# The order of steps in four engine programs, written anew

**Profile.** One profiled execution on the slowest core, in us unless ns is written; L12 is line 12 of the kernel. 1 busy time (PEld: TensorE's weight loads), 2 busy tenths in 40 slices (PEclk: granted clock), 3 DMA queues, 4 the chain that ended last, 5 costly groups with the idle time before them and its releaser, 6 DMA issues.

```text
span 151.0 us, 3041 instructions; the slowest of 8 cores (148.3 to 151.0 us)
## 1 busy us (share of the span) xinstructions
PE 132.8 (88%) x977; PEld 104.6 (69%) x977; DVE 104.3 (69%) x299; ACT 95.1 (63%) x222; POOL 72.9 (48%) x117
## 2 busy tenths in 40 slices
PE   7759959999799969979999998899899999788780
PEld 7539845544453528837969997899889999758670
DVE  2265499989994994995866759999635855934252
ACT  4595506888389946977786674475689768034350
POOL 7423076989575750874356646186415820300201
PEclk9995699999999999999999999999999999999999
DMA  4799633452850000000000000000000000000000
GB/s 80 166 269 265 189 68 109 106 117 102 181 177 4 0 0 0 0 4 0 0 0 4 2 2 4 0 0 0 0 4 0 0 0 7 2 17 4 0 0 17
DMA packets 4127, 7.19 MB, mean 48 GB/s; under 512 B 720, under 2 KB 1936, under 8 KB 4112
## 3 DMA queue, kind: packets, MB, share of 16 engines
q1 hardware_dynamic: 4112, 7.00, 17.7%
HBM read 6.87 MB, written 0.13 MB: 46 GB/s over the span
## 4 chain that ended last, share of the span: by engine, by line
PE 54%; DVE 28%; issue 9%; ACT 3%; DMA 2%; POOL 1%; SPq 1%; POOLq 0%; DVEq 0%
PE ps L681 10%; PE ps L683 8%; PE ps L682 8%; DVE negmax L1036 6%; PE ps L731 5%; PE ps L757 4%; PE ps L770 3%; PE ps L729 3%; DVE hid L1128 2%; DMA const<-in_const 2%; DVE max_parts L1046 2%; PE ps L836 2%; PE ps L709 2%; DVE xres L992 2%; DVE stats L981 1%
## 5 line engine op out<-in xcount | busy, mean ns | idle before, releaser
L483 POOL TENSOR_TENSOR hid_lo<-hid,hid_hi 128x256 fp32r<-128x256 f32 x39 | 28.4, 738 | 29.2 <-ACT hid_hi L594 20.7
L1036 DVE TENSOR_REDUCE negmax<-ps 128x1 f32<-128x512 f32 (+3 forms) x44 | 25.6, 633 | 5.0 <-PE ps L731 5.0
L681 PE MATMUL ps<-x_hi,up_hi 128*128 128x256 f32 x88 | 26.3, 299 | 0.7 <-DVE hid L1128 0.4
L533 ACT ACTIVATE work<-ps 128x512 f32<-128x512 f32 x40 | 22.6, 596 | 4.5 <-PE ps L757 4.1
L683 PE MATMUL ps<-x_hi,up_lo 128*128 128x256 f32 x88 | 24.8, 282 | 0.0
L682 PE MATMUL ps<-x_lo,up_hi 128*128 128x256 f32 x88 | 24.7, 281 | 0.0
L586 ACT ACTIVATE tanh<-ps 128x256 f32<-128x256 f32 x44 | 16.7, 382 | 10.2 <-PE ps L683 8.2
L731 PE MATMUL ps<-kstack,qstack 128*128 128x128 f32 (+3 forms) x64 | 21.5, 420 | 0.0
L461 POOL TENSOR_TENSOR ln_root<-ln_var,power 128x1 f32<-128x1 f32 (+1 forms) x12 | 7.2, 602 | 26.8 <-DVE ln_var L988 26.3
L594 ACT ACTIVATE hid_hi<-hid 128x256 fp32r<-128x256 f32 x39 | 15.8, 416 | 4.7 <-DVE hid L1128 4.1
L456 POOL TENSOR_TENSOR up_lo<-raw,up_hi 128x640 fp32r<-128x640 f32 (+1 forms) x8 | 13.4, 1693 | 10.6 <-ACT up_hi L527 10.6
(11 more groups left out here) (164 smaller groups left out, 271.9 us busy)
## 6 DMA issues: line engine op xcount, KB each, us to landing
raw<-in_up SPq DMA_DIRECT2D x4, 384.0 KB, 5.9
raw<-in_up SPq DMA_DIRECT2D x4, 320.0 KB, 4.7
raw<-in_down SPq DMA_DIRECT2D x2, 384.0 KB, 6.4
raw<-in_down SPq DMA_DIRECT2D x2, 320.0 KB, 5.1
f<-in_f SPq DMA_DIRECT2D x2, 256.0 KB, 5.2
raw<-in_mask SPq DMA_DIRECT2D x1, 384.0 KB, 3.1
down_last<-in_down SPq DMA_DIRECT2D x1, 384.0 KB, 5.9
xT<-in_xT SPq DMA_DIRECT2D x2, 128.0 KB, 2.9
```

The costliest lines, as they stand in the source:

```text
L483: gp.tensor_tensor(hid_lo[:, i % N_HID, :], hid[:, i % N_HID, :], hid_hi[:, i % N_HID, :].bitcast(FP32), ALU.subtract).then_inc(pool_hidlo, 1)
L533: sc.activation(work[:, n % NU, :], ps[:, EXACT_BANKS[n], :], ACT.Exp, scale=SCALE0).then_inc(act_exp, 1)
L681: mm(dst, hi, vhi, start=start, stop=False, skip_group_check=True)
L1036: ve.tensor_reduce(negmax[:, t, g0:g0 + hn, h], ps[:, MAX_BANKS[j], 0:hn * n].rearrange("p (g n) -> p g n", g=hn), axis=AX.X, op=ALU.max, ...
```

**Starting point.**

| | before |
|---|---|
| time, median of 3 runs | 151.99 us (151.17 to 153.19) |
| span of the profiled execution, slowest core | 151.0 us (cores 148.3 to 151.0) |
| TensorE busy with matmuls | 132.8 us, 88% |
| VectorE busy | 104.3 us, 69% |
| ScalarE busy | 95.1 us, 63% |
| GpSimd busy | 72.9 us, 48% |
| median granted clock of the two dies | 0.981 and 0.994 |

**Computes.**

```python
x = layernorm(x + attn0(x))   # 16 query heads of 8, 4 key heads, causal softmax, inner layernorm, Wo
x = layernorm(x + moe(x))     # top 2 of 4 open experts, hidden width 704:
                              # h = silu(x @ w1[e]) * (x @ w3[e]); y = sum(cw[e] * (h @ w2[e]))
x = layernorm(x + attn1(x))   # one head: q, k of width 64, causal softmax, values of width 128
x = layernorm(x + ffn1(x))    # hidden = x @ W1 + b1; q = hidden + phase * imag * 0.1, with
                              # imag = w_imag * sin(theta + 0.1 * hidden); relu(q) @ W2 + b2
```

**Patch.** Only the four strings of steps change. Every step that an engine had, it still has, once and with the same waits inside; no step moves to another engine, and the number of `warm` matmuls and of everything else is the same. The diff, cut:

```diff
 PE_ORDER = """
-    stack_in:5-7 values_in:0 max_scores:0-2 stack_in:8-9 max_scores:3-8 max_rows:0 max_scores:9-12 unit:0-1
-    max_scores:13 unit:2 max_scores:14 unit:3 max_scores:15 max_rows:1 max_scores:16-17 unit:4-5 max_scores:18-19
-    unit:6 values:0 unit:7 max_scores:20 unit:8 max_scores:21 heads_back:0 unit:9 max_scores:22 unit:10 max_scores:23
-    unit:11 max_scores:24-28 values:1 max_scores:29 values:2 max_rows:3 max_scores:30-31 heads_back:1 unit:12-13
-    max_scores:32-33 unit:14 max_scores:34 unit:15 max_scores:35 unit:16-17 max_scores:36 unit:18 max_scores:37
-    unit:19 values:3 unit:20 values:4 z_turn:0 unit:21 max_scores:38-39 unit:22 project:0 unit:23 max_scores:40-41
-    unit:24 max_scores:42 unit:25 values:5 unit:26 max_scores:43 unit:27 x1_turn:0 values:6 up:0 weights1:0 up:1
-    max_rows:2 heads_back:3 up:2 unit:28 gate:0 unit:29-30 up:3 unit:31 down:0 unit:32 up:4 unit:33-34 values:7
-    unit:35 z_turn:1 down:1 unit:36 up:5-6 values:8 down:2 up:7-8 down:3 unit:37-38 project:1 up:9 unit:39 up:10
-    down:4 values:9 down:5 up:11 heads_back:2 down:6-7 y_turn:0 down:8 up:12 down:9-10 up:13 z_turn:2 down:11 up:14
-    project:2 up:15 down:12-13 y_turn:1 down:14 up:16-17 down:15 x1_turn:1 down:16 up:18-19 down:17 x1_turn:2 up:20
-    down:18-19 up:21 gate:1 down:20-21 y_turn:2 down:22 up:22-23 down:23 up:24 y_turn:3 up:25-26 down:24 up:27 down:25
-    up:28 down:26 up:29 down:27 up:30-31 x2_turn:0 own_turn:0 up:32 values1:0 queries1:0 masks1:0 up:33 scores1:0
-    down:28-29 up:34 y_turn:4 down:30-32 up:35-36 down:33-34 probs1_turn:0 up:37 attend1:0 up:38 down:35 up:39
-    y_turn:5 up:40 x3_turn:0 down:36 up:41 down:37 ffn_up:0 down:38-41 up:42-43 down:42-43 y_turn:6 down:44-47
-    masks1:1 ffn_down:0 warm:22 own_turn:1 x2_turn:1 queries1:1 values1:1 scores1:1 warm:19 probs1_turn:1 warm:9
-    attend1:1 warm:25 x3_turn:1 warm:3 ffn_up:1 warm:47 ffn_down:1
+    stack_in:5-7 max_scores:0-4 stack_in:8-9 max_scores:5-8 max_rows:0 max_scores:9-11 unit:0-1 values_in:0
+    max_scores:12-13 unit:2 max_scores:14 unit:3 max_scores:15 max_rows:1 max_scores:16-18 unit:4-5 values:0
+    max_scores:19-20 unit:6-7 max_scores:21 heads_back:0 max_scores:22 unit:8 max_scores:23 unit:9 max_scores:24-26
+    unit:10-11 max_scores:27-28 values:1-2 max_scores:29 max_rows:3 max_scores:30 heads_back:1 max_scores:31 unit:12
+    max_scores:32 unit:13 max_scores:33 unit:14-15 max_scores:34-36 unit:16 max_scores:37 unit:17 max_scores:38
+    z_turn:0 unit:18 max_scores:39 unit:19 max_scores:40 project:0 unit:20 max_scores:41-43 unit:21-22 values:3
+    unit:23-24 x1_turn:0 values:4 unit:25 up:0 unit:26 up:1 unit:27 weights1:0 values:5-6 max_rows:2 heads_back:3 up:2
+    unit:28 gate:0 unit:29-30 up:3 unit:31 down:0 unit:32 up:4 unit:33 down:1 unit:34 up:5 unit:35 up:6 z_turn:1
+    down:2 unit:36-37 down:3 up:7 unit:38 up:8 unit:39 project:1 down:4 up:9 values:7-9 down:5 up:10 heads_back:2
+    up:11 y_turn:0 down:6-7 up:12 down:8-9 up:13-14 down:10 z_turn:2 up:15-16 project:2 down:11 up:17-18 y_turn:1
+    down:12 up:19 down:13-14 x1_turn:1 up:20-21 x1_turn:2 down:15-17 up:22-24 gate:1 down:18 up:25 y_turn:2 down:19-21
+    up:26-27 down:22-23 up:28-29 y_turn:3 down:24-25 up:30-32 down:26 own_turn:0 down:27 x2_turn:0 down:28 queries1:0
+    down:29 masks1:0 scores1:0 up:33 y_turn:4 down:30-31 up:34-35 probs1_turn:0 down:32 values1:0 down:33-35 up:36-38
+    attend1:0 up:39-40 down:36-38 y_turn:5 up:41 x3_turn:0 up:42 ffn_up:0 down:39-41 up:43 down:42-45 y_turn:6
+    down:46-47 ffn_down:0 warm:22 own_turn:1 x2_turn:1 queries1:1 masks1:1 scores1:1 values1:1 warm:19 probs1_turn:1
+    warm:9 attend1:1 warm:25 x3_turn:1 warm:3 ffn_up:1 warm:47 ffn_down:1
 """
 """
...
-    stack:0-6 values_out:0 stack:7 maxima:0-2 stack:8 maxima:3-4 parts:0 maxima:5-8 stack:9 maxima:9-11 parts:1
-    maxima:12-21 divide:0 maxima:22-27 parts:3 maxima:28-31 divide:1 z_variance:0 maxima:32-36 z_out:0 maxima:37-39
-    residual:0 maxima:40-41 x1_out:0 maxima:42-43 parts:2 x1_low:0 hidden:0-1 divide:3 z_variance:1 hidden:2
...
-    z_variance:2 y_sum:0 hidden:11 z_out:2 hidden:12-13 residual:2 hidden:14-15 y_sum:1 x1_out:2 hidden:16-17 x1_low:1
-    hidden:18-19 x1_low:2 picks:0 hidden:20 angles:0 logits_out:1 hidden:21 choose:1 y_sum:2 hidden:22-23 y_sum:3
...
-    hidden:31-32 queries1_out:0 hidden:33 maxima1:0 y_sum:4 hidden:34 probs1_out:0 hidden:35-36 residual3:0
-    hidden:37-38 x3_out:0 y_sum:5 hidden:39-41 wrap:0-1 activate:0-1 hidden:42 y_sum:6 hidden:43 y_sum:7 x2_variance:1
-    residual4:0 x2_out:1 own_rows:1 y_out_rows:0 own_turned:1 queries1_out:1 maxima1:1 probs1_out:1 residual3:1
-    x3_out:1 wrap:2-3 activate:2-3 residual4:1 y_out_rows:1
+    stack:0-7 maxima:0-4 stack:8 parts:0 stack:9 maxima:5-11 parts:1 maxima:12-14 values_out:0 maxima:15-24 divide:0
+    maxima:25-27 parts:3 maxima:28-30 divide:1 z_variance:0 maxima:31-34 z_out:0 maxima:35-39 residual:0 maxima:40-41
+    x1_out:0 maxima:42-43 x1_low:0 parts:2 picks:0 hidden:0-1 divide:3 z_variance:1 logits_out:0 hidden:2 choose:0
...
+    y_sum:0 hidden:12 z_out:2 hidden:13-16 residual:2 hidden:17 x1_out:2 y_sum:1 hidden:18-19 x1_low:1 hidden:20-21
+    x1_low:2 angles:0 hidden:22-23 logits_out:1 hidden:24 choose:1 y_sum:2 hidden:25-28 y_sum:3 x2_variance:0
+    mixture:1 hidden:29-30 x2_out:0 own_turned:0 queries1_out:0 hidden:31-32 maxima1:0 y_sum:4 angles:1 own_rows:0
+    probs1_out:0 hidden:33-38 residual3:0 hidden:39 x3_out:0 y_sum:5 hidden:40-41 wrap:0-1 activate:0-1 hidden:42-43
+    y_sum:6-7 x2_variance:1 x2_out:1 own_turned:1 queries1_out:1 maxima1:1 residual4:0 own_rows:1 probs1_out:1
+    residual3:1 x3_out:1 wrap:2-3 activate:2-3 residual4:1 y_out_rows:0-1
 """
 POOL_ORDER = """
-    weight_parts:0-3 causal:0-3 weight_parts:4-5 causal:4-7 weight_parts:6-8 causal:8-11 z_root:0 weight_parts:9-10
-    x1_root:0 weight_parts:11-12 hidden_low:0 causal:12 z_root:1 causal:13-15 hidden_low:1-7 x1_root:1 hidden_low:8-9
-    z_root:2 hidden_low:10-13 x1_root:2 hidden_low:14-24 x2_root:0 hidden_low:25-34 x3_root:0 hidden_low:35 x3_bias:0
-    hidden_low:36-38 x2_root:1 y_root:0 x3_root:1 x3_bias:1 y_root:1
+    weight_parts:0-3 causal:0-3 weight_parts:4-5 causal:4-9 z_root:0 weight_parts:6 causal:10-11 x1_root:0
+    weight_parts:7-9 hidden_low:0-2 z_root:1 hidden_low:3 causal:12-13 hidden_low:4 causal:14-15 weight_parts:10
+    hidden_low:5 x1_root:1 weight_parts:11 hidden_low:6-9 z_root:2 hidden_low:10-12 weight_parts:12 hidden_low:13-14
+    x1_root:2 hidden_low:15-25 x2_root:0 hidden_low:26-35 x3_root:0 hidden_low:36-38 x3_bias:0 x2_root:1 x3_root:1
+    x3_bias:1 y_root:0-1
 """
```

More of the change, by code:

```diff
@@ L153 @@
+    attend1:0 up:39-40 down:36-38 y_turn:5 up:41 x3_turn:0 up:42 ffn_up:0 down:39-41 up:43 down:42-45 y_turn:6
+    down:46-47 ffn_down:0 warm:22 own_turn:1 x2_turn:1 queries1:1 masks1:1 scores1:1 values1:1 warm:19 probs1_turn:1
+    warm:9 attend1:1 warm:25 x3_turn:1 warm:3 ffn_up:1 warm:47 ffn_down:1
 """
 ACT_ORDER = """
-    low_part:5-7 keys_out:4-7 weight_high:0 low_part:8-9 weight_high:1-2 rows_in:0 weight_high:3 exp:0-3 weight_high:4
-    rows_in:1 exp:4 weight_high:5 exp:5-6 uT_out:0 exp:7-9 weight_high:6 exp:10-11 weight_high:7-8 uT_out:1 rows_in:3
@@ L157 @@
[L157 to L170, removed]
+    low_part:5-7 weight_high:0-1 keys_out:4-6 low_part:8 keys_out:7 low_part:9 weight_high:2-4 rows_in:0 exp:0
+    weight_high:5 exp:1-3 rows_in:1 exp:4-5 uT_out:0 exp:6-11 uT_out:1 rows_in:3 exp:12-15 weight_high:6 exp:16-17
@@ new lines @@
+    zT_out:0 exp:18-23 x1_high:0 weight_high:7 exp:24-25 x1T_out:0 weight_high:8 exp:26-27 weight_high:9 tanh_out:0-1
+    wqk1_out:0 uT_out:3 rows_in:2 hidden_high:0-1 tanh_out:2 exp:28-30 tanh_out:3 exp:31 hidden_high:2 exp:32
+    tanh_out:4 gate_tanh:0 exp:33-34 hidden_high:3 tanh_out:5 exp:35 tanh_out:6 exp:36-37 hidden_high:4 tanh_out:7
+    zT_out:1 tanh_out:8 weight_high:10 hidden_high:5-6 exp:38 tanh_out:9 exp:39 hidden_high:7-8 weight_high:11
+    uT_out:2 yT_out:0 hidden_high:9 tanh_out:10-12 hidden_high:10-12 tanh_out:13-14 zT_out:2 tanh_out:15
@@ new lines @@
+    hidden_high:13 tanh_out:16 hidden_high:14 yT_out:1 tanh_out:17-18 hidden_high:15 tanh_out:19 hidden_high:16-17
+    x1_high:1 x1T_out:1 tanh_out:20-21 x1_high:2 yT_out:2 tanh_out:22 hidden_high:18 x1T_out:2 hidden_high:19-20
+    tanh_out:23-24 load_sines:0 tanh_out:25 hidden_high:21 gate_tanh:1 hidden_high:22-23 tanh_out:26 hidden_high:24-25
+    yT_out:3 tanh_out:27-31 hidden_high:26-29 x2T_out:0 phase_sines:0 tanh_out:32 hidden_high:30-31 yT_out:4 probs1:0
+    hidden_high:32 tanh_out:33-35 hidden_high:33-34 yT_out:5 v1_out:0 tanh_out:36-38 hidden_high:35-37 tanh_out:39-40
@@ L171 @@
+    hidden_high:38 x3T_out:0 tanh_out:41 angle:0-1 sine:0 yT_out:6 sine:1 tanh_out:42-43 rectify:0-1 x2T_out:1
+    load_exps:1 v1_out:1 probs1:1 load_sines:1 x3T_out:1 angle:2-3 sine:2-3 rectify:2-3
 """
 DVE_ORDER = """
```

(13 more changed lines are left out.)

**Estimate beforehand.** It took VectorE to bound the kernel from 20 to 40 us, mostly TensorE to 128 us, then a serial chain through layer 1's slot 1. 151.99 - 1.0 - 0.4 - 1.0 = 149.6 us; 8 chances in 10 between 147.2 and 152.3.

**Outcome.** The kernel now needs 6.5% less time.

The kernel with the new order takes 143.01 us (median of 4 runs, 141.45 to 144.04); the kernel before, with one more run taken beside it, 152.25 us (151.17 to 153.19). The medians lie 9.2 us apart. In some executions the cores of one die are granted a lower clock; of the others alone, the ratio is 0.9353 (95% interval 0.9272 to 0.9433), 6.5% faster. The time is outside the range of the prediction.

The account below looks back on a forecast made before the run.

Parts of the forecast that it names:

- three terms: Savings forecast at the start (1.0 us), in the middle (0.4 us net) and in the tail (1.0 us).
- Only idle time can be won, since the amount of work doesn't change: Whole kernel: with work unchanged, only idle time of the engine that bounds a stage can be won; no size.
- Start, 1.0 us for `values_in`: TensorE's opening: values_in, 1.30 us, moved behind max_scores:11 gives VectorE its first maxima earlier; 1.0 us won.
- Middle, 0.4 us net: TensorE, 50 to 70 us: finer mixing of units, ups and downs may win 1 us; 0.4 us net.
- Tail, 1.0 us for layer 1's last slot: Serial chain after 128 us: values1:1 behind the scores, 0.3 us, and VectorE steps off the path, 0.7 us.
- The 0.7 us of VectorE steps: Tail: residual4:0, own_rows:1 and y_out_rows:0 leave the path ahead of own_turned:1, partly hidden before; 0.7 us.
- The way to the other side: x1 chains close ahead of ups stall TensorE 1 to 2 us at two places; late weight splits add waits; 154 us.

**Why the prediction was right or wrong.**

The prediction said 149.6 us, from 147.2 to 152.3; the kernel takes 143.01. The direction was right, the size a quarter of what came (2.4 us forecast, 9.2 measured). Of the three terms that gave the direction, one wasn't won when its move was made alone, one came to nothing and one was a tenth of what its stage gave, so that the sign was right owes something to luck.

**The main cause.** Two causes of about the same size, some 4 us each of 9.5, make up the gain. The first is that short VectorE instructions on which TensorE waits no longer stand beside long GpSimd instructions that hold them up. `parts:0` and `parts:3` are such: two instructions each on the row maxima of one tile of rows, 0.43 us when alone; `x1_out:0`, the normalisation of the first rows for the experts, is another. Shown: with nothing but three waits added, which keep GpSimd's splits of the weights out of the way of these three, the old order takes 149.26 us beside 152.40, and 144.0 to 145.2 us on cores near full clock, where it had 148.3 and 149.1. With the splits cut away the distance between the orders falls from 9.5 to about 5 us. The second is the order of everything after 54 us: put in alone, it wins 4.2 us between TensorE's step `heads_back:3` (about 57 us) and its step `down:42` (about 120 us), and with the three waits the two add up to 143.78 us. Of the remaining 1.5 to 2 us, in the opening, about 1 is there when the first scores begin; the rest was not taken apart.

**"Only idle time can be won, since the amount of work doesn't change": the step that failed.** It took busy time for work. VectorE's busy time fell by 6.1 us, from 104.3 to 98.2, with the same 299 instructions, because an instruction that is held up counts as busy. The row that shows 9.90 us busy of 10 from 20 to 30 us was read as VectorE at its limit; on its core `parts:0` took 2.25 us across the start of that row, and 1.8 of them were waiting. TensorE's busy time fell too, by 4.4 us: the matmuls of `up` start 0.12 us apart in the chain but are shown 0.28 us long, so a wait shorter than the difference doesn't show as idle. The chain of waits had the hint in plain sight: the same instruction, L1046, stood in it with 1.49, 1.50 and 0.23 us.

```profile
20.31 1.49 DVE max_parts L1046
...
38.26 1.50 DVE max_parts L1046
...
56.38 0.23 DVE max_parts L1046
```

**Start, 1.0 us for `values_in` (the products that make the values) moved behind the first scores: not won when moved alone.** That kernel took 153.74 us beside 153.27. Its first scores began 1.07 us sooner, but TensorE still waited 2.06 us for `parts:0`, because that step ended only when GpSimd's split did; 0.6 us were left when the wait was over, and `values_in` itself, now in the next stretch, took them back. In the new order two splits are done before `parts:0` and the third begins after it, and it fell from 2.57 to 0.43 us. The step that waits for it, `max_rows:0`, begins 3.5 us earlier (15.78; 19.24): 2.1 by the shorter `parts:0`, 1.3 by its earlier start. Compared with the kernel that has the three waits and the later order, the new one has its first scores 1.1 us earlier and keeps that lead; this fits the 1.0 us of the prediction once nothing is held, but `values_in` was not moved by itself in a kernel with the waits.

**Middle, 0.4 us net: mis-sized, it was 4.2.** The idle rows between 50 and 70 us were read as the whole stake, and everything from 70 to 128 us was put at nothing. With the order after 54 us changed alone, 1.3 us of the 4.2 were won by 74 us and 2.9 after it. The old trace has TensorE idle there too, 1.14 us from 90 to 100 and 0.47 from 100 to 110 us; the prediction had no term for them.

```profile
90.00:100.00 10.00, 8.86 (x71) 8.36 (x71) 8.99 (x36) 5.85 (x19) 4.35 (x6) 1.00 0.01 2
100.00:110.00 10.00, 9.53 (x75) 8.91 (x74) 8.28 (x27) 5.64 (x18) 5.89 (x9) 1.00 0.00 0
```

Two of the waits are seen in the old trace. The first is `choose:0` (the choice of the experts on VectorE), 3.19 us long beside GpSimd's `causal` (its mask on the probabilities) and `hidden_low` (its low parts of the hidden values), 1.61 in the new kernel, with `z_out:1` behind it, for which TensorE's `z_turn:1` waits 0.8 us. GpSimd and VectorE there, in the kernel before:

```profile
63.05 0.64 POOL L470 TENSOR_SCALAR_AFFINE_SELECT work<-work 128x512 f32<-128x512 f32 x1
...
64.91 0.73 POOL L483 TENSOR_TENSOR hid_lo<-hid,hid_hi 128x256 fp32r<-128x256 f32 x1
```

```profile
63.04 0.69 DVE L1100 TENSOR_TENSOR cmp<-cmp,before 128x32 f32<-128x32 f32 x1
63.77 0.59 DVE L1102 TENSOR_TENSOR cmp<-cmp 128x32 f32<-128x32 f32 x1
64.39 0.19 DVE L1103 TENSOR_REDUCE lgx<-cmp 128x8 f32<-128x32 f32 x1
```

The reduction, with one input, ran its 0.19 us beside a `causal` step unharmed; the two with two inputs in SBUF didn't. The second is a wait of order and of holding together. In the old chain of waits `picks` and the nine small instructions of `angles:0` stand ahead of `logits_out:1` (L1086), for which TensorE's `y_turn:2` waits 1.1 us:

```profile
90.87 1.34 DVE pick_ident L1159 x4
92.21 0.33 DVE hid L1128
92.54 0.30 DVE th L1015
...
93.67 0.70 DVE th L1020
...
94.88 0.17 DVE lg L1086
...
95.09 0.44 PE ps L849 x2
```

Two of them are longer than their like: one of the four `picks` took 0.76 us (the others 0.28) and L1020 0.69 (its neighbours 0.17), each ending 0.03 to 0.09 us after a `hidden_low` of GpSimd. These 1.0 us are about as long as TensorE's wait. In the new order `picks:0` runs between 46 and 50 us (core 7) and `angles:0` 1.8 us ahead of `logits_out:1`; the wait is gone from TensorE's rows (L849 before 1.1 us idle, its line after 0.0). How the 4.2 us divide between order and held instructions isn't settled.

**Tail, 1.0 us for layer 1's last slot: nothing won.** From the last `y_sum` to the last normalisation the old chain ran from 128.39 to 148.71 us, 20.32 us, the new one from 119.09 to 139.47, 20.38. The piece of it that was priced, in the new chain:

```profile
122.94 0.30 DVE xT L1161
...
123.28 0.50 PE ps L882 x2
...
124.25 1.10 PE ps L908 x2
125.34 0.46 PE ps L892 x4
...
125.82 0.39 ACT work L610
126.21 0.69 ACT work L615 x2
```

VectorE's copy (L1161) comes 3.85 us after the start of the tail, where it came after 4.04; the scores (L908) 5.16 after, where they came after 5.26. Then it is given back. `values1:1` (L892) is now behind the scores, its copy on ScalarE (L610) still ahead of the exponentials (L615), and these begin 7.12 us after the start of the tail in both. The 0.7 us of VectorE steps had been hidden behind GpSimd's root (0.72 us in the new chain) and TensorE's turn, more than was allowed for.

**The way to the other side**, stalls because `x1_turn:2` comes close ahead of `up:22`, didn't come: TensorE is 10.00 us busy of 10 from 60 to 90 us.

**What to carry to other kernels.**

Before pricing a change of order, compare the shortest and the longest duration of each instruction form: one that takes 0.23 us here and 1.49 there isn't working but held, and the row of the other engine that ends at the same moment names the holder. On this chip VectorE and GpSimd can't be scheduled as if they were independent; a small step of VectorE on the critical path is worth a wait on GpSimd, even one that delays GpSimd's own work. When steps are moved behind others on one engine, check that what reads them on the next engine was moved as well, or the gain ends there.

**What was not expected of the hardware.**

The wait on TensorE goes with a loss of clock. In the kernel with only `values_in` and `values_out` moved, all eight cores had the clock halved, starting between 17.8 and 20.2 us and for 3.4 to 10.2 us; with the new order from 54 us on alone, all eight; in the kernel before, four of eight (from 19.7 to 20.7 us); with the three waits, with the splits cut away, and in the new order, none from a start in this stretch. Windows of core 6 of the kernel with `values_in` moved:

```profile
14.00:18.00 4.00, 2.28 (x17) 1.63 (x16) 3.72 (x5) 1.92 (x4) 4.00 (x3) 1.00 0.88 280
18.00:22.00 4.00, 3.36 (x17) 2.90 (x17) 4.00 (x8) 1.33 (x2) 1.11 (x2) 0.57 0.66 160
```

and of core 2 of the kernel with the three waits:

```profile
14.00:18.00 4.00, 3.99 (x29) 3.27 (x27) 3.57 (x8) 2.84 (x5) 1.91 (x2) 1.00 0.62 190
18.00:22.00 4.00, 3.67 (x23) 2.19 (x22) 4.00 (x8) 2.38 (x4) 4.00 (x3) 1.00 0.52 140
```

TensorE, 2.28 us busy of 4 while it waited for `parts:0`, was then granted 0.57 on the mean, that is the lower level (1.2 GHz) for 3.4 us; without the wait it kept the upper one (2.4 GHz). It isn't strict: core 7 of the kernel before was 3.22 and then 2.48 us busy of 4 in these windows and kept 1.00. So a held instruction on VectorE may be paid twice, which would also spread the times of the cores; that the wait causes the loss was not tested. What share of the 9.2 us this is wasn't measured by itself.
